# Softmax division moved behind a projection per head, in 64-row matmuls

**Profiler page.** One profiled execution on the slowest core, in us unless ns is written; L12 is line 12 of the kernel. 1 busy time (PEld: TensorE's weight loads), 2 busy tenths in 40 slices (PEclk: granted clock), 3 DMA queues, 4 the chain that ended last, 5 costly groups with the idle time before them and its releaser, 6 DMA issues.

```text
span 2343.5 us, 46238 instructions
## 1 busy us (share of the span) xinstructions
PE 2190.0 (93%) x16254; PEld 1588.6 (68%) x16254; DVE 1593.6 (68%) x3152; ACT 1549.5 (66%) x3729; POOL 1711.0 (73%) x1698
## 2 busy tenths in 40 slices
PE   4489689999999999999999999999999999997697
PEld 4389556666666666666666666666666666665696
DVE  7556356777777777777777777777777776765464
ACT  4223267777777777777777777778777878775232
POOL 5736467878787878787878787878787878775355
PEclk9999889999999999999999999999999999999799
DMA  8355212111212121212121212121212121211242
GB/s 265 124 179 170 74 55 63 51 55 47 64 46 64 46 64 46 64 46 64 48 64 50 62 51 64 46 69 42 68 42 69 42 68 42 64 44 39 102 150 84
DMA packets 99061, 169.72 MB, mean 72 GB/s; under 512 B 17296, under 2 KB 35088, under 8 KB 98512
## 3 DMA queue, kind: packets, MB, share of 16 engines
q1 hardware_dynamic: 88592, 143.54, 19.1%
q0 software_dynamic: 10240, 23.22, 2.8%
HBM read 36.38 MB, written 47.48 MB: 36 GB/s over the span
## 4 chain that ended last, share of the span: by engine, by line
PE 81%; POOL 3%; DVE 2%; ACT 1%; issue 1%; DMA 1%; SPq 0%; DVEq 0%; ACTq 0%; POOLq 0%
PE ps L961 19%; PE ps L946 19%; PE ps L933 18%; PE ps L918 7%; PE ps L982 5%; PE ps L974 3%; PE ps L855 3%; PE ps L840 2%; POOL ql L518 1%; PE ps L896 1%; PE ps L882 1%; PE ps L798 1%; ACT probs L673 0%; PE ps L825 0%; PE ps L791 0%
## 5 line engine op out<-in xcount | busy, mean ns | idle before, releaser
L1312 DVE TENSOR_REDUCE negmax<-ps 128x2 f32<-128x1024 f32 x512 | 614.0, 1220 | 238.3 <-PE ps L933 236.7
L673 ACT ACTIVATE probs<-ps,negmax 128x512 f32<-128x512 f32 x1024 | 696.6, 688 | 84.7 <-DVE negmax L1312 82.5
L946 PE MATMUL ps<-ident,probs 128*128 128x128 f32 x4096 | 542.2, 276 | 4.3 <-DVE x L1345 1.8
L946 PEld LDWEIGHTS ps<-ident,probs 128*128 128x128 f32 x4096 | 460.1, 141 | 95.3 <-ACT arena L681 50.4
L503 POOL TENSOR_TENSOR qk<-rope_t,rope 128x512 f32<-128x512 f32 x255 | 326.5, 1283 | 257.5 <-ACT rope_t L659 236.1
L961 PE MATMUL ps<-arena,ckv 128*64 128x256 f32 x4096 | 498.6, 386 | 0.9 <-DVE arena L1319 0.9
L1319 DVE COPY arena<-ps 128x512 f32<-128x512 f32 x512 | 352.7, 689 | 96.8 <-PE ps L946 96.4
L961 PEld LDWEIGHTS ps<-arena,ckv 128*64 128x64 f32 x4096 | 271.6, 137 | 154.4 <-issue 42.6
L518 POOL TENSOR_TENSOR ql<-qk,qh 128x512 fp32r<-128x512 f32 x255 | 328.0, 1307 | 51.2 <-ACT qh L666 50.6
L681 ACT COPY arena<-ps 128x512 f32<-128x512 f32 x512 | 303.3, 592 | 76.7 <-PE ps L946 76.7
L513 POOL TENSOR_TENSOR qk<-qk,rope_t 128x512 f32<-128x512 f32 x255 | 325.9, 1278 | 36.9 <-POOL rope_t L508 0.5
(11 more groups left out here) (146 smaller groups left out, 2733.0 us busy)
## 6 DMA issues: line engine op xcount, KB each, us to landing
rope_t<-rope_t SPq DMA_DIRECT2D x512, 128.0 KB, 2.0
stack<-parts SPq DMA_DIRECT2D x60, 256.0 KB, 4.0
slot_rows<-zeros SPq DMA_DIRECT2D x8, 1290.0 KB, 8.4
arena<-slot_rows SPq DMA_DIRECT2D x16, 516.0 KB, 5.2
slot_rows<-zeros SPq DMA_DIRECT2D x1, 5200.0 KB, 21.1
arena<-slot_rows SPq DMA_DIRECT2D x16, 260.0 KB, 3.9
expert_rows<-zeros SPq DMA_DIRECT2D x16, 256.0 KB, 2.9
w1s<-in_w SPq DMA_DIRECT2D x16, 256.0 KB, 3.6
```

The source lines that it names most:

```text
L673: act.activation(probs[:, v % 2 * 2 + h, :], ps[:, S_BANK + v % 2 * 2 + h, :], ACT.Exp, bias=negmax[:, v % 2, h:h + 1], accum_out=den[:, p ...
L946: last = pe.transpose(ps[:, T_BANK + h, c * P:(c + 1) * P], probs[:, v % 2 * 2 + h, c * P:(c + 1) * P], ident[:, :])
L1312: nc.vector.tensor_reduce(negmax[:, v % 2, :], ps[:, S_BANK + v % 2 * 2:S_BANK + v % 2 * 2 + 2, :], AX, ALU.max, negate=True).then_inc(a_m ...
```

**Timings so far.**

| what | before |
|---|---|
| median of 3 runs | 2345.71 us (2344.58 to 2346.96) |
| the profiled execution, its own time | 2345.44 us |
| its span in the profile | 2343.5 us |
| TensorE busy / VectorE / ScalarE / GpSimd | 2190.0 / 1593.6 / 1549.5 / 1711.0 us |
| share of the span's last-ending chain on TensorE | 81% |
| granted TensorE clock, mean | 0.982 |
| eight transposes of probabilities (L946) in the chain | 0.87 to 1.02 us |
| maximum over one score tile of two heads (L1312), mean | 1220 ns |
| exponential of one tile and head (L673), mean | 688 ns, and 202 ns for its sum |

**Reference program.**

```python
x = x + 0.5 * ffn(layernorm(x))          # 8 experts, top 1, capacity 1280 rows
x = x + attention(layernorm(x))
x = x + 0.5 * ffn(layernorm(x))

def attention(h):                        # h scaled and shifted by ln_scale, ln_bias
    c_q, c_kv = h @ w_down_q.T, h @ w_down_kv.T           # 64 latents each
    q = rope(c_q @ w_up_q.T)             # 16 heads of 64
    k = rope(c_kv @ w_up_k.T)
    v = c_kv @ w_up_v.T
    attn = softmax(q @ k.T / 8)          # 512 x 512 for each head and sequence
    return concat(attn @ v) @ w_out.T
```

**Modification.** The value sums now leave PSUM undivided. The projection is made for each head by itself, from 64 rows of `oT` and 64 rows of `wvo`, the first head into `O_BANK` and the second into `M_BANK`. VectorE multiplies each query tile of each projection by that head's reciprocals, which are one value per partition there, and adds x in the same instruction. `spread`, `spread_out`, `rdx` and `bcs` are gone. The additions of the first head stand ahead of the maximum of tile 3, those of the second behind it. The transposes of tile 2 and the first half of the values stand ahead of the small matmuls of the step, with a wait on the first head's additions (`a_half`). ScalarE's copy of tile 2 moves ahead of its small work, VectorE's copy of tile 2 behind its own. Before the steps, the matmuls and copies of the first sequence's latents are put in another order.

```diff
@@ ScalarE
-            def spread_out(n):
-                if n >= 1:
-                    act.wait_ge(a_o, n)
-                act.wait_ge(a_bc, n + 1)
-                act.copy(bcs[:, :], ps[:, M_BANK, :]).then_inc(a_bcs, 1)
@@ ScalarE, pair
                     evac(n - 1, 1 - par, GT - 1)
-                    spread_out(n - 1)
                 exps(n, par, 1)
...
                 exps(n, par, 3)
+                evac(n, par, 2)
                 if c == 2 and route:
                     later_rows_T(b - 1)
...
-                evac(n, par, 2)
@@ ScalarE, first sequence
             l_norm_again(0)
-            l_norm(0)
             l_hT_out(0, S_BANK)
...
+            l_norm(0)
+            raw(0, 0)
             l_out_v(0, S_BANK + 3)
-            for z in range(2):
-                raw(0, z)
+            raw(0, 1)
@@ TensorE
-            def spread(n, up_next):
-                if up_next:
-                    pe.wait_ge(a_raw, n * 2 + 6)
-                else:
-                    pe.wait_ge(a_add, n + 2)
-                pe.wait_ge(a_rden, n + 1)
-                for v in range(GT):
-                    last = pe.transpose(ps[:, M_BANK, v * P:(v + 1) * P], rdx[:, v, :], ident[:, :])
-                last.then_inc(a_bc, 1)
             def project(n):
                 c = n % PAIRS
                 pe.wait_ge(a_o, n + 1)
+                pe.wait_ge(a_raw, 2 * min(n + 3, STEPS))
                 for j in range(GT):
-                    last = pe.matmul(ps[:, M_BANK, j * D:(j + 1) * D], oT[:, c % 2, j * P:(j + 1) * P], wvo[:, c, :],
-                                     start=True, stop=True)
+                    for h in range(2):
+                        r = h * DH
+                        last = pe.matmul(ps[:, (O_BANK, M_BANK)[h], j * D:(j + 1) * D],
+                                         oT[r:r + DH, c % 2, j * P:(j + 1) * P], wvo[r:r + DH, c, :],
+                                         start=True, stop=True)
                 last.then_inc(a_y, 1)
@@ TensorE, pair
                 scores(n, n % 2, 2)
-                if n >= 1:
-                    spread(n - 1, n + 1 < STEPS)
                 turn(n, 0)
...
                 scores(n, n % 2, 3)
+                turn(n, 2)
+                if n >= 1:
+                    pe.wait_ge(a_half, n)
+                values(n, 0)
                 if n >= 1:
                     pe.wait_ge(a_add, n + 2)
...
-                turn(n, 2)
-                values(n, 0)
@@ TensorE, first sequence
-            l_down_v(0, S_BANK + 3)
-            pe.wait_ge(l_ckv, 1)
             pe.wait_ge(s_wr, 1)
...
-            for z in range(2):
-                up(0, z)
+            up(0, 0)
+            l_down_v(0, S_BANK + 3)
+            up(0, 1)
+            pe.wait_ge(l_ckv, 1)
@@ VectorE
                 nc.vector.reciprocal(rden[:, :, :], den[:, par, :, :]).then_inc(a_recip, 1)
-                dve.wait_ge(a_recip, n + 1)
-                if n >= 1:
-                    dve.wait_ge(a_bc, n)
-                for h in range(2):
-                    last = nc.vector.tensor_copy(
-                        rdx[:, :, h * LAT:(h + 1) * LAT],
-                        rden[:, h, :].rearrange("p (v o) -> p v o", o=1).to_broadcast([P, GT, LAT]))
-                last.then_inc(a_rden, 1)
             def values_out(n, par):
                 dve.wait_ge(a_y, n + 1)
-                dve.wait_ge(a_bcs, n + 1)
                 dve.wait_ge(a_pv, n * 2 + 6)
-                nc.vector.tensor_tensor(oT[:, par, :], ps[:, O_BANK, :], bcs[:, :], ALU.mult).then_inc(a_o, 1)
-            def add_out(n, b):
+                nc.vector.tensor_copy(oT[:, par, :], ps[:, O_BANK, :]).then_inc(a_o, 1)
+            def add_out(n, b, h):
                 dve.wait_ge(a_y, n + 3)
-                nc.vector.tensor_tensor(xt(b, 0, GT), ps[:, M_BANK, :], xt(b, 0, GT), ALU.add).then_inc(a_add, 1)
+                if h == 0:
+                    dve.wait_ge(a_recip, n + 1)
+                else:
+                    dve.wait_ge(a_half, n + 1)
+                for j in range(GT):
+                    last = V.scalar_tensor_tensor(xt(b, j), ps[:, (O_BANK, M_BANK)[h], j * D:(j + 1) * D],
+                                                  rden[:, h, j:j + 1], xt(b, j), ALU.mult, ALU.add)
+                last.then_inc((a_half, a_add)[h], 1)
@@ VectorE, pair
                 evac(n, par, 1)
                 if n >= 1:
-                    add_out(n - 1, (n - 1) // PAIRS)
+                    add_out(n - 1, (n - 1) // PAIRS, 0)
+                maxima(n, 3)
+                if n >= 1:
+                    add_out(n - 1, (n - 1) // PAIRS, 1)
                 if c == 0 and route:
...
                 if c == 5 and route:
                     hots(f, b - 1)
-                maxima(n, 3)
                 if c == 5 and prep:
                     l_plus(b + 1)
                 if c == 6 and route:
                     dve.wait_ge(f.row, b)
                     weights(f, b - 1, (b - 1) % 2 * 2)
+                evac(n, par, 2)
...
-                evac(n, par, 2)
```

More of the change, by code:

```diff
@@ L136, in macaron_kernel @@
         oT = sb("oT", [P, 2, SEQ])
-        bcs = sb("bcs", [P, SEQ])
         negmax = sb("negmax", [P, 2, 2])
@@ L142, in macaron_kernel @@
         xh = sb("xh", [P, SEQ])
-        rdx = sb("rdx", [P, GT, 2 * LAT])
         pT = arena[:, :, :].rearrange("p a (h c q) -> p a h c q", h=2, c=GT)
@@ L250, in macaron_kernel @@
         a_recip = sem("a_recip")
-        a_rden = sem("a_rden")
         a_t = sem("a_t")
@@ L254, in macaron_kernel @@
         a_pTb = sem("a_pTb")
-        a_bc = sem("a_bc")
-        a_bcs = sem("a_bcs")
+        a_half = sem("a_half")
         a_pv = sem("a_pv")
@@ L773, in _ @@
             evac(STEPS - 1, 1, GT - 1)
-            spread_out(STEPS - 1)
             n = BATCH - 1
@@ L1088, in _ @@
             values(STEPS - 1, 1)
-            spread(STEPS - 1, False)
+            pe.wait_ge(a_add, STEPS + 1)
             project(STEPS - 1)
@@ L1450, in _ @@
             values_out(STEPS - 1, 1)
-            add_out(STEPS - 1, BATCH - 1)
+            for h in range(2):
+                add_out(STEPS - 1, BATCH - 1, h)
             n = BATCH - 1
```

**Predicted.** The prediction took TensorE work without a gap to bound each attention step, with GpSimd's rotation loop just beside it. A gain of 0.25 us a step, 32 us in all, gave 2314 us, 2288 to 2344 in 8 of 10 cases.

**After the run.** Run time went down by 0.93%.

| | before | after |
|---|---|---|
| median | 2346.34 us (4 runs, 2344.58 to 2347.0) | 2324.23 us (4 runs, 2323.72 to 2324.95) |
| ratio | | 0.9907, 95% interval 0.989 to 0.9924 |
| span of the profiled execution | 2343.5 us | 2322.2 us |
| TensorE / VectorE / ScalarE / GpSimd busy | 2190.0 / 1593.6 / 1549.5 / 1711.0 us | 2139.2 / 1700.7 / 1496.1 / 1713.9 us |
| share of TensorE in the chain that ended last | 81% | 57% |

The kernel became 22 us faster, 0.9%. TensorE's share of the chain fell by far more than its work: the chain now runs through other engines in part of the steps. In a step of the first pair of a sequence it leaves TensorE at 1452.96 us, passes through VectorE (among others the additions), ScalarE and GpSimd's rotations, and comes back to TensorE only at 1472.81 us.

The account below looks back on a forecast made before the run.

Parts of the forecast that it names:

- TensorE's net saving of 0.3 us a step: Attention stage, TensorE: four transposes gone, 0.59 us, less 0.27 us for the projection's sixteen half-height matmuls, 0.3 us less a step.
- The additions hidden, by little: VectorE, about 0.95 us a head: second head's additions end 3.3 us after the projection, TensorE asks after 3.7 us.
- GpSimd's loop gives back 0.3 to 0.5 us in most steps: GpSimd's rotations: the 0.39 us wait for ScalarE's rounding closes; nearly no gain in the step with the latents' norm.
- 0.25 us in each step, 32 us in all: Attention stage, 128 steps: the expected gain from TensorE's saving and GpSimd's shrinking loop together.
- The strongest way to the other side: 64-row matmuls hardly overlap (+0.13 us), second head's additions 0.15 us late, each step: 2381 us; slower by over 0.2%: 0.11.
- The reordering of the first latents, under 1 us: Before the steps, first sequence's latents: their new order of matmuls and copies was put at under 1 us.

**Why the prediction came out right, and where it was off.**

The change made the kernel faster because it takes four transposes a step off TensorE, on which the attention stage waits. The number that shows it: with four idle transposes put back alone, the changed kernel took 2356.34 us in place of 2324.23, 32 us more, and lost the whole gain. The forecast was 2314 us with a range of 2288 to 2344; the direction and the range held, and the gain of 32 us was forecast where 22 were measured. That it came this near is luck in part, as two errors worked against each other: TensorE saved more than was forecast, and the new order of instructions, forecast at no cost, is where some 14 us appear to go.

- **TensorE's net saving of 0.3 us a step** was too small. The four transposes were worth 0.59 us in the chain, or 0.49 from their start to the start of what follows. The projection did not grow from 1.03 to 1.3 us: sixteen 64-row matmuls and the next score tile take 1.79 us, the eight full ones and that tile took 1.92. So 64-row matmuls on the two halves of the array overlapped fully, and TensorE had about 0.49 + 0.13 = 0.6 us less to do in a step; 0.4 to 0.5 us of it came through in the two pairs of heads that gained most (14.80 to 14.32 and 14.10 to 13.69 us). The Trainium skill, in "TensorEngine Tiling (Array Packing)", section "Theoretical Speedup", gives up to twofold for operands of up to 64 rows; by that, the trace agrees.
- **The additions hidden, by little**: right in effect, mis-sized in length. Four take 1.12 us, not 0.95. In the order of the change they are nearly hidden: with three of four left out the kernel took 2322.75 us. In the first pair of a sequence the next scores start 0.06 us after the second head's last addition, and in the pair that makes the next latents of q and k the matmuls of those start 0.05 us after it, so there TensorE did wait for them, by up to about 0.1 us; elsewhere they end 0.19 us or more ahead. But only that order hides them. With all additions and the old order of the queues the kernel took 2589.47 us, as TensorE then waits 1.82 us in most steps. The new order is what makes the change pay: the forecast's sum relies on it, but asks nothing for it.
- **GpSimd's loop gives back 0.3 to 0.5 us in most steps**: the size was right for steps without small work (the matmuls and copies for routing and for the next latents), which went from 13.91 to 13.61 us, and the wait for ScalarE's rounding did close. But "most steps" was too many: of the eight pairs of a sequence three gained 0.3 us or more. And that loop is not set by GpSimd's work: with 1.3 us of it left out, the step without small work stayed at 13.61 us, and GpSimd waited 1.16 us for ScalarE. The limit is the row of exponentials, rounding and low parts that begins at the transposes of tile 1, and it hides 0.2 us of what TensorE saved.
- **0.25 us in each step, 32 us in all**: this term was off, as it set no price on the new order. With the division left out altogether and the old order kept, the kernel before took 2310.11 us, 35 us less: that is what the removed work is worth. The change keeps some 21 to 22 of it and is 14 us slower (2324.23 - 2310.11). The length of the additions is not where that goes, as leaving out three of four saved only 1.5 us. By the traces it goes where the small matmuls moved. In the three pairs in which ScalarE has small work of its own, turning tile 2 right behind the scores waits 0.26 us for its exponentials. In the pair that makes the next latents of q and k the up-projection waits 0.71 us for VectorE to empty their bank, and this pair grew from 14.84 to 15.39 us.
- **The strongest way to the other side**, matmuls that hardly overlap and second additions 0.15 us late in each step, did not occur: the matmuls overlapped, and the additions were late only as said above.
- **The reordering of the first latents, under 1 us**: the up-projection of the second step starts 0.4 us earlier in the changed kernel (303.2 against 303.6 us). That is not clear of noise, as the same start of the stage in other kernels with the new order ends anywhere from 301.9 to 303.9 us.

What stays open is the exact split of the 14 us. The waits named above are read from the trace, not from a run that removes each, and a wait is not its price: the third of the three pairs with the 0.26 us wait, the one with the gate, is only 0.08 us behind the kernel without division (14.64 against 14.56), the other two 0.30 and 0.32 us. With the old order and one addition of four the kernel took 2329.2 us, but there even the short additions came 0.27 us late, so that run doesn't price the order by itself.

**What to carry to other kernels.**

When work is taken off the engine that sets the pace, ask for each kind of step what else would end just behind it: here 0.6 us saved was worth 0.4 to 0.5 us in two of eight steps and nothing, or less than that, in two others. Moving a broadcast scale behind a matmul trades a wide operation for several narrow ones that take longer (2.24 us instead of 0.69) and hold a PSUM bank meanwhile, so price the handover of that bank before anything else: with one order of the queues the kernel took 2589 us, with the other 2324. And when small matmuls are moved to the end of a step to make room for it, see who waits for their results, and which wait they used to cover.

**What the runs showed of the hardware.**

- Small VectorE operations on two SBUF operands can take nearly as long as one GpSimd operation, where one is under way. The groups of VectorE in the changed kernel, 1200:1800:

```profile
L1158 DVE TENSOR_TENSOR pos<-pos,hot 128x32 f32<-128x32 f32 x6 | 6.3, 1047 | 0.0
L1119 DVE SCALAR_TENSOR_TENSOR hot<-ra,rev 128x32 f32<-128x32 f32 x5 | 5.2, 1037 | 0.0
L1151 DVE TENSOR_TENSOR pos<-ps,carry 128x32 f32<-128x32 f32 x6 | 1.1, 192 | 0.0
```

  In the kernel before, the first two took 566 and 764 ns. GpSimd's products last 1.28 us, and one was under way each time: in one such step GpSimd's ran from 1567.73 to 1569.00 us, and the 128x32 product (L1158) from 1568.01 to 1569.06. All eleven operations of the first two rows end some 0.05 us behind the GpSimd product that was under way when they began. A product of the same size and with two SBUF operands took 0.18 us at 1529.38 us, when GpSimd's last operation was just ending (1529.39). The third row, with one operand in PSUM, took 192 ns, but no operation of GpSimd was under way beside it, so it does not show whether PSUM helps. The Trainium skill, "GPSIMD Engine Reference", section "Key points", says that the two engines share SBUF interfaces and get in each other's way on VectorE instructions with two SBUF inputs; the trace agrees.
- TensorE's clock fell again and again through the attention stage of the kernel with the long waits: the granted clock from 1200 to 1800 us was 0.97 there and 1.00 in all the others. Windows of that kernel (window, us, busy time and count by engine, granted clock, DMA share, GB/s):

```profile
1317.00:1320.00 3.00, 2.80 (x12) 1.81 (x14) 3.00 (x6) 0.63 (x2) 2.54 (x3) 0.77 0.10 37
1320.00:1323.00 3.00, 3.00 (x20) 1.65 (x18) 1.76 (x3) 1.29 (x5) 0.71 (x1) 0.66 0.14 51
1323.00:1332.00 9.00, 9.00 (x72) 6.09 (x70) 6.14 (x8) 5.84 (x14) 6.17 (x5) 1.00 0.46 117
```

  TensorE had been idle for 2.08 us just before, until 1317.20 us. The shares 0.77 and 0.66 are means of windows in which the clock was at 1.2 GHz for a part and at 2.4 GHz for the rest; sixteen value matmuls there took 3.06 us in the chain instead of 1.88. The run's mean clock was 0.955, where the changed kernel has 0.984: a wait that recurs can cost more than its own length.
